# Sums of late wide items on GpSimd in the last chunk, weight pieces of twelve columns, later turns

**Trace summary.** One profiled execution on the slowest core, in us unless ns is written; L12 is line 12 of the kernel. 1 busy time (PEld: TensorE's weight loads), 2 busy tenths in 40 slices (PEclk: granted clock), 3 DMA queues, 4 the chain that ended last, 5 costly groups with the idle time before them and its releaser, 6 DMA issues.

```text
span 1202.7 us, 22894 instructions
## 1 busy us (share of the span) xinstructions
PE 1171.0 (97%) x5936; PEld 450.7 (37%) x5936; DVE 1052.5 (88%) x1722; ACT 880.3 (73%) x6505; POOL 572.9 (48%) x607
## 2 busy tenths in 40 slices
PE   6999999999999999999987999999999999999998
PEld 3333343333334333333322333333333333433333
DVE  5888999999988899999976798889999999899970
ACT  0003999979658689997875897687899676678861
POOL 5655655555555554555555555555355555400000
PEclk9999999999999999999998999999999999999999
DMA  7234554244343443544444443243544443241000
GB/s 215 66 94 113 131 146 121 80 105 126 100 104 102 136 113 85 147 110 105 110 84 109 127 108 91 75 97 92 134 103 113 108 135 82 69 99 60 20 1 0
DMA packets 143782, 120.72 MB, mean 100 GB/s; under 512 B 92658, under 2 KB 112642, under 8 KB 143652
## 3 DMA queue, kind: packets, MB, share of 16 engines
q1 hardware_dynamic: 122852, 96.81, 30.2%
q0 software_dynamic: 19200, 19.70, 8.0%
q10 hardware_dynamic: 1600, 2.76, 0.8%
HBM read 81.96 MB, written 0.01 MB: 68 GB/s over the span
## 4 chain that ended last, share of the span: by engine, by line
PE 61%; POOL 17%; DMA 11%; issue 9%; ACT 1%; SPq 0%; ACTq 0%; POOLq 0%
PE ring L878 26%; POOL rows L624 17%; PE z_ps L900 13%; PE ring L883 12%; DMA rows<-tbl,idx_now 9%; PE ring L906 7%; PE ring L910 2%; DMA words<-rows 1%; ACT wide_prod L691 1%; DMA planes<-words 1%; SPq L558 0%; DMA idx_now<-idx 0%; PE ring L859 0%; PE ring L914 0%; ACT e_t L650 0%
## 5 line engine op out<-in xcount | busy, mean ns | idle before, releaser
L624 POOL DMA_INDIRECT rows<-tbl,idx_now x600 | 572.1, 954 | 470.1 <-DMA rows<-tbl,idx_now 297.2
L691 ACT ACTIVATE wide_prod<-wide_prod 128x64 f32<-128x64 f32 x3184 | 760.3, 241 | 37.0 <-DVE wide_prod L772 32.9
L758 DVE TENSOR_TENSOR prod<-ring,e_t 128x512 f32<-128x512 f32 x1048 | 651.3, 682 | 62.3 <-PE ring L878 61.2
L691 ACT ACTIVATION_READ_ACCUMULATOR wide_prod<-wide_prod 128x1 f32 x3184 | 596.4, 187 | 0.0
L878 PE MATMUL ring<-e_t,w 64*128 64x512 f32 x2256 | 560.4, 604 | 15.0 <-ACT e_t L650 9.3
L878 PEld LDWEIGHTS ring<-e_t,w 64*128 64x128 f32 x2256 | 224.9, 187 | 312.3 <-issue 192.8
L772 DVE TENSOR_TENSOR wide_prod<-ring,rows 128x512 f32<-128x512 f32 x472 | 302.3, 682 | 35.1 <-PE ring L883 34.0
L900 PE MATMUL z_ps<-prod,strip 128*32 128x512 f32 x2176 | 266.2, 605 | 0.0
L883 PE MATMUL ring<-w,e_t 64*128 64x512 f32 x944 | 253.6, 607 | 3.3 <-ACT h L700 3.3
L883 PEld LDWEIGHTS ring<-w,e_t 64*128 64x128 f32 x944 | 92.2, 187 | 132.4 <-issue 96.0
L650 ACT ACTIVATE e_t<-planes 128x1024 uint16<-128x1024 uint16 x71 | 81.8, 1165 | 66.5 <-DMA planes<-words 63.7
(11 more groups left out here) (25 smaller groups left out, 70.0 us busy)
## 6 DMA issues: line engine op xcount, KB each, us to landing
w<-weights SPq DMA_DIRECT2D x122, 384.0 KB
planes<-words SPq DMA_DIRECT2D x284, 64.0 KB
rows<-tbl,idx_now POOLq DMA_INDIRECT x600, 2.6
w<-w1z SPq DMA_DIRECT2D x14, 256.0 KB
z_t<-tbl SPq DMA_DIRECT2D x10, 224.0 KB
w<-weights SPq DMA_DIRECT2D x8, 256.0 KB
w<-hot_ids ACTq DMA_DIRECT2D x7, 256.0 KB
w<-weights SPq DMA_DIRECT2D x7, 192.0 KB
```

The lines of the kernel that those rows point to most:

```text
L624: nc.gpsimd.indirect_dma_start(out=fields([tile], slice(slot, slot + 1), t)[:, 0, f, :], out_offset=None, in_=tables[m * 2 + f], in_offset ...
L691: last = nc.scalar.activation(products, products, ACT.Copy, accum_out=z_b[:, h, t, col:col + 1])
L758: nc.vector.tensor_tensor(dst[:, j, :], ring[:, bank, :], e_t[:, k, :], ALU.mult).then_inc(t_free, 1)
```

**Old kernel.**

| | before |
|---|---|
| time, median of 3 runs | 1202.8 us (1202.19 to 1202.98) |
| the profiled execution: own time, span | 1204.48 us, 1202.7 us |
| TensorE matmuls busy | 1171.0 us (97%) |
| VectorE busy | 1052.5 us (88%) |
| ScalarE busy | 880.3 us (73%) |
| GpSimd busy | 572.9 us (48%) |
| one wide item's sums on VectorE (L781) | 1208 ns |
| one of 16 activations of such sums on ScalarE (L691) | 241 ns, and 187 ns to read the accumulator |
| one gather on GpSimd (L624) | 954 ns, 600 of them |
| GpSimd's last gather starts | 1042.80 us |
| weight loads | 142, most of 384 KB |

**Computes.**

```python
e = jnp.stack([tbl_f[ids[:, f]] for f in range(40)], axis=1)      # (2048, 40, 64)
p = inputs[:, rowidx]                                             # 780 pairs
q = inputs[:, colidx]
out = jnp.einsum('bie,fie,bif->bi', p, param, q)                  # (2048, 780)
h = jnp.concatenate([z, dense_ctx], axis=1)                       # 780 + 16
h = jnp.maximum(h @ W_top1 + b_top1, 0.0)                         # 512
h = jnp.maximum(h @ W_top2 + b_top2, 0.0)                         # 256
y = h @ W_top3
```

**Change tried.** In the last chunk, VectorE makes the sums of wide items at the first three tower steps only (2, 3 and 3 items); the six of the last four steps go away from it. From item 104 of that chunk on, every second wide item (14 of them) is summed by GpSimd, after its gathers, by five halving additions in place and a sixth into `z_b`; ScalarE makes the others. The weight ring becomes three slots of twelve columns where it had six of six, with the same space, and the other loads on SyncE are re-spaced to match. Every turn stands 14 items behind the last wide item that it reads, where it stood 11 behind.

```diff
-PIECE = 6
-W_SLOTS = 6
+PIECE = 12
+W_SLOTS = 3
...
-TURN_LAG = 11
+TURN_LAG = 14
...
-VECTOR_SUMS = [None, [3, 2, 0, 2, 1, 2, 0], [2, 1, 2, 2, 1, 1, 2], [2, 3, 3, 2, 2, 1, 1]]
+VECTOR_SUMS = [None, [3, 2, 0, 2, 1, 2, 0], [2, 1, 2, 2, 1, 1, 2], [2, 3, 3, 0, 0, 0, 0]]
+POOL_FROM = 104
+LAST = CHUNKS - 1
...
+BY_POOL = [(LAST, v) for i, v in enumerate(WIDE_ORDER[LAST])
+           if PLACE[LAST, "wide", v] >= LAST * NI + POOL_FROM and i % 2 == 0 and (LAST, v) not in BY_VECTOR]
...
-                half_landed(1 + piece // 2)
+                half_landed(piece)
                 load(piece)
...
-                behind = piece - MLP_BEHIND - 1
-                if 0 <= behind < 2 * ZT and behind % 2 == 0:
-                    load_w1(0, behind // 2)
-                behind = piece - W1_AGAIN
-                if 0 <= behind < 2 * ZT and behind % 2 == 0:
+                if MLP_BEHIND < piece <= MLP_BEHIND + ZT:
+                    load_w1(0, piece - MLP_BEHIND - 1)
+                if W1_AGAIN <= piece < W1_AGAIN + ZT:
                     sp.wait_ge(step_ps, KH1)
-                    load_w1(1, behind // 2)
+                    load_w1(1, piece - W1_AGAIN)
...
+            def fold(c, v, folds):
+
+                m, t = WIDES[v]
+                h, first = divmod((m - FIXED) * WIDE_PAIRS, P)
+                products = wide_prod[:, W_NUMBER[c, v] % WIDE_SLOTS, :, :].rearrange("p j (i e) -> p (j i) e", e=E)
+                wait_turned(pool, c, v)
+                pool.wait_ge(t_free, through(PLACE[c, "wide", v]))
+                width = E // 2
+                while width > 1:
+                    nc.gpsimd.tensor_tensor(products[:, :, 0:width], products[:, :, 0:width],
+                                            products[:, :, width:2 * width], ALU.add).then_inc(folded, 1)
+                    folds += 1
+                    pool.wait_ge(folded, folds)
+                    width //= 2
+                nc.gpsimd.tensor_tensor(z_b[:, h, t, first:first + WIDE_PAIRS], products[:, :, 0],
+                                        products[:, :, 1], ALU.add).then_inc(reduced_p, 1)
+                return folds
+
+            folds = 0
+            for c, v in BY_POOL:
+                folds = fold(c, v, folds)
...
-                    if (c, v) not in BY_VECTOR:
+                    if (c, v) not in BY_VECTOR and (c, v) not in BY_POOL:
                         reduce(c, v)
```

More of the change, by code:

```diff
@@ L486, in bilinear_tower @@
         reduced_v = sem("reduced_v")
+        reduced_p = sem("reduced_p")
+        folded = sem("folded")
         turned = sem("turned")
@@ L499, in wait_reduced @@
                 engine.wait_ge(reduced_v, by_vector)
-            if wides > by_vector:
-                engine.wait_ge(reduced_s, wides - by_vector)
+            by_pool = sum(own in BY_POOL for own in ALL_WIDES[:wides])
+            if by_pool:
+                engine.wait_ge(reduced_p, by_pool)
+            if wides > by_vector + by_pool:
+                engine.wait_ge(reduced_s, wides - by_vector - by_pool)
         def wait_turned(engine, c, v):
```

**Estimate beforehand.** The prediction took TensorE to bound the kernel where the sums move, its matmuls busy without a gap. It summed 1202.8 - 1.2 - 0.8 + 0.4 = 1201.2 us, with a range of 1195.5 to 1208 us.

**Effect.** Change in run time: +0.77%.

| | before | after |
|---|---|---|
| time, median | 1202.89 us (10 runs, 1201.82 to 1204.48) | 1212.28 us (9 runs, 1205.82 to 1218.51) |
| ratio, 95% interval | | 1.0077 (1.0054 to 1.0099) |
| span of the profiled execution | 1202.7 us | 1211.8 us |
| TensorE busy, idle in that span | 1171.0, 31.7 us | 1171.8, 40.0 us |
| ScalarE busy | 880.3 us | 850.4 us |

The kernel became slower by 0.8%, although ScalarE and VectorE do less.

A forecast was written before the change was run, and what follows sets the result against it.

The forecast's parts named there:

- Taking sums from both engines in the last chunk: Last chunk, TensorE full: moving sums off VectorE and ScalarE wins only what matmuls lose by coming a little late, -1.2 us.
- the small excesses that were counted: Between 1098 and 1150 us: about five runs of four matmuls taking some 0.25 us too long, read as lateness.
- ScalarE's relief: Last chunk: ScalarE gets back a net of eight items, 55 us, nearly all of it off the path.
- GpSimd's additions hold up nobody: After GpSimd's gathers are out: each addition has some six items of time, so nobody should be held up.
- Turns three items later cost nothing: Turns moved three items later: the same work for TensorE, which waits for nothing now, 0 us.
- The first piece brings twice the bytes at the start: Kernel start: the first weight piece brings twice the bytes among the tables, +0.4 us, an estimate.
- Larger weight pieces move the same bytes with half the issues: Weight loads: same bytes, half the issues; -0.8 us was put on the third chunk's waits together with earlier row transposes.
- an earlier batch of row transposes: Third chunk: may take a little from waits of 9.3 us for embeddings and 3.3 us for an activation; within the -0.8 us.
- The strongest case against the forecast: Two chunk starts: a twelve-column slot comes free late, SyncE is inside a row transpose, 3.8 us wait each; 1209 us.
- the chance of slower: Whole kernel: chance 0.26 of being slower by over 0.2%, against 0.37 for faster and 0.37 for within 0.2%.

The follow-up runs named there:

- the last two experiments: Changed kernel with two weight loads ahead of row transposes: 1209.41 us, ratio 1.0067; changed kernel without the piece of one column: 1206.17 us, ratio 1.0023.

**Why the prediction was wrong.**

The main cause: at the start of the second chunk TensorE waited twice for weights, 4.0 and 8.0 us, because the ring of three slots of twelve columns lost a whole slot to a piece of a single column, and the next two loads then stood behind row transposes in SyncE's program. The pieces of twelve alone made the kernel slower by 1.4% (ratio 1.0139, 1.0115 to 1.0162). The changed kernel without the piece of one column had neither wait and a ratio of 1.0023 (0.9999 to 1.0046), where the whole change had 1.0077 (1.0054 to 1.0099).

How it works: SyncE issues weight loads and row transposes from one list, and a transpose makes it wait for gathers, which come about every 13 us. A piece is asked for when the piece three (before: six) places ahead of it is used up, after the transposes that fall due by then. The load for item 200 went out at 305.75 us, half a microsecond before TensorE wanted it, and took 4.5 us to be of use. The load for item 212 had its slot from 306 us on, but two transposes were next, and it went out at 332.04 us. With both loads put ahead of the transposes before them, and the piece of one column left in, both waits were gone too: it takes the lost slot and the transposes together. The Trainium skill, on the page "DMA: Bandwidth & Descriptors", section "Anatomy of one DMA — SWDGE (gpsimd) path", says that a semaphore wait happens on the issuing sequencer before dispatch and not in the DMA engines. The trace agrees, here with SyncE as the issuer: transfers ran at 8 to 30 GB/s from 320.3 to 327.1 us, while the load stood in SyncE's list, and their burst of 335 to 429 GB/s came after the load had gone out.

What became of the 12 us: the granted clock was 0.50 of full speed for a few microseconds after each wait (310 to 312 us and 336 to 340 us), and TensorE came out some 15 us late. At the third chunk's start, where it waits for gathered embeddings in seven of the eight traces of this case, it could have made up for most of that, as its idle time there was 12.6 us before. It was 9.2 us after, because GpSimd's gathers came 8.7 us late as well (the 341st started at 606.31 us against 597.61 us). In all eight the span is the start of that gather plus 603.1 to 605.9 us, and the 40 gathers up to it took 76.2 to 76.7 us in the three traces with both waits for weights, 66.7 to 67.9 us in the five without. Why the gathers are slower after the waits is open; each batch of four waited longer for the one before it to land, 16.2 us in four waits against 7.9 us.

Step by step:

- Taking sums from both engines in the last chunk wins only what matmuls lose by coming a little late, -1.2 us. Right in mechanism, four times too large in size: 0.3 us was gained there, and the four traced kernels with the sums on GpSimd took 211.9 to 212.1 us for that part, the four without 212.3 to 212.5 us. Most of the small excesses that were counted are no lateness: six groups of four matmuls that take 1.06 to 1.09 us instead of 0.86 us, five of them right behind another kind of work, are still there, and two others went. ScalarE's relief was also sized too high, at 55 us: its busy time fell by 30.0 us for 128 activations fewer, as the reading of an accumulator overlaps the activations (they start every 0.24 us in the trace). The sums on GpSimd alone gave a ratio of 1.0021 (1.0001 to 1.0042), so no gain in the whole.
- GpSimd's additions hold up nobody. Right. One item took it 3.6 us (1056.82 to 1060.44 us), and the next came some 7 us after; VectorE's multiplications kept their 681 ns median with GpSimd at work. The Trainium skill, page "GPSIMD Engine Reference", section "Elementwise — side-by-side cycle accounting", gives about 2.6 cycles an element for two inputs at 1.2 GHz, an estimate of 1.11 us for the first addition of 512; the trace has 1.27 us, and the trace decides.
- Turns three items later cost nothing. Right to within 0.2%: alone they gave 1.0020 (1.0002 to 1.0039), the same as the sums alone, and no new wait of over 1 us at the second chunk's start.
- The first piece brings twice the bytes at the start, +0.4 us. Not seen: TensorE's idle time in the first 100 us is 15.7 us before and 15.6 us after.
- Larger weight pieces move the same bytes with half the issues, and an earlier batch of row transposes takes a little from the third chunk's waits, -0.8 us. This is the step that failed. The number of bytes and of issues was the wrong thing to count. What counts is how many columns the ring holds ahead and at what moments SyncE can ask for more. The pieces brought 12.0 us of new idle time. Nor was anything won at the third chunk's start: the idle time there fell by 3.4 us, from 12.6 to 9.2 us, as TensorE came to it some 15 us late. With the two waits gone, without the piece of one column, it was 14.6 us.
- The strongest case against the forecast named this very mechanism, a coarse slot that comes free late while SyncE is in a row transpose, and priced it with 3.8 us at each of two chunk starts, 1209 us. It was nearly right (one chunk start, two waits of 4.0 and 8.0 us), though that the price came near the measured time is in part luck, as it knew neither of the lower clock nor of the late gathers. It was left out of the sum, and the chance of slower was put at 0.26. How the first chunk's columns fill pieces of twelve was not looked at. The time, 1212.28 us, lies over the range of 1195.5 to 1208 us.

Open: with the two loads put ahead of the transposes both waits left the trace too, yet the time was 1209.41 us (1.0067), more than without the one column. In the traces these two kernels are alike (spans of 1205.2 and 1205.0 us); the other executions have no trace. Open also is why the pieces alone lost more than the whole change, 1.4% against 0.8%; the two were measured beside different runs of the kernel before. The traced execution of the pieces alone, the fastest of five, had both waits and still took 1205.62 us, as its gathers were 5.4 us ahead of the changed kernel's before the stretch in which both fell back; the other four took 1213.97 to 1215.77 us. That the remaining 0.2% of the sums, of the turns and of the kernel without the one column is a real cost can't be told from the runs.

**What to carry to other kernels.**

Before a ring of buffers is made coarser with the same space, list for every piece how full it is, when its slot comes free, when its first user comes, and what stands between in the issuing engine's program: a piece that is nearly empty takes a whole slot, a sixth of a ring of six and a third of a ring of three. Work taken off engines that the bounding engine never waits for is worth only the idle time shown for it, here 0.3 us for 7 us of VectorE and 30 us of ScalarE. An early wait costs the end only what a later wait does not take up, so after finding it follow what the later one hangs on: here the start of one gather told the span of eight traces to within 3 us. When a wait is put down to an engine, look whether that engine's result was the one needed; a load in flight at the moment when the wait ends is the other candidate.

**What the runs showed that was not expected.**

One program scatters more than a trace lets one think: the changed kernel took 1205.82 to 1218.51 us and the pieces alone 1205.62 to 1215.77 us. The kernel before took 1201.82 to 1204.48 us beside the first of them, but 1196.76 to 1209.66 us beside the last two experiments, so that differences of 0.2% are at the edge of what these runs tell. Idle time at one chunk's start went with less at the next: 3.4 us less in the changed kernel's trace, against 12.0 us of new waits, and 10.3 us less in the trace of the pieces alone, against 11.1 us.
